# A selective-scan layer: high parts of two operands copied by ScalarE at other places, and limits and a transposition moved

### Which function is being tuned?

```
xr, gate = split(x @ W_in.T);  xr = xr + t_emb
xc = silu(conv4(xr) + b);      xn = layernorm(xc)
B, C, dt = split(xn @ W_xproj.T);  dt = tanh(dt @ W_dt.T + b_dt) * 0.01
Ad = 1 - dt * tanh(A_log);     Bd = B * min(norm(xn), 1)
h  = clip(h * Ad + Bd * xt, -10, 10);   yt = C . h        # step by step
out = x + ((y + D * xn) * silu(gate)) @ W_out.T
```

### What was edited?

The high part of `wd` is copied by ScalarE (`high_coefs`, two activations of 128 x 256 elements) in the place of one copy on VectorE; VectorE keeps the low part (`low_coefs`), behind the seventh pair of updates, and the limits come behind the eighth. The reciprocal moves from `input_coefs` to `decays`. In odd tiles `turn_coefs` stands behind the last quarter of the output product. The copy of xn's high part is taken from behind the sum of squares and put behind `copy_out`; GpSimd's low part goes behind the first convolution.

```diff
                         project_out(2, T, j, c)
-                        turn_coefs(U, j, c)
+                        if j == 0:
+                            turn_coefs(U, j, c)
                         project_out(3, T, j, c)
+                        if j == 1:
+                            turn_coefs(U, j, c)
...
-            def square_and_high(U, p):
+            def square(U, p):
                 act.wait_ge(xn_done, U + 1)
                 act.wait_ge(nmin_done, U)
                 act.wait_ge(ssq_done, U + 1)
                 nc.scalar.activation(xhi[:].bitcast(F32), xn[p][:], ACT.Square, accum_out=nsq[:]).then_inc(nsq_done, 1)
+
+            def high_part(U, p):
                 act.wait_ge(nsq_done, U + 1)
                 nc.scalar.activation(xhi[:], xn[p][:], ACT.Copy).then_inc(hi_done, 1)
...
+            def high_coefs(U, j, c):
+                bank, _ = bank_use(f"sm.{j}", c)
+                act.wait_ge(coef_step, 8 * U + 8)
+                wdf = wd[:].rearrange("p t q h n c -> p (t q) h n c")
+                bqn = wb[bank][:, 2 * P:3 * P].rearrange("p (a n) -> p a n", n=2 * NB)
+                bqd = bqn.unsqueeze(2).to_broadcast([P, 2 * TS, 2, 2 * NB])
+                nc.scalar.activation(wdf[:, :, :, :, 0], bqd, ACT.Copy).then_inc(wd_high, 1)
+                nc.scalar.activation(wdf[:, :, :, :, 1], bqd, ACT.Copy).then_inc(wd_high, 1)
...
-                        square_and_high(U, 1 - j)
+                        square(U, 1 - j)
                         tanh_dt(U, j, c)
                         expand(U)
                         scale_taps(f"xrB.{j}", q + 1, f, c)
                         copy_out(T, j, j, c)
+                        high_part(U, 1 - j)
                         silu_gate(0, T, j, c)
+                        high_coefs(U, j, c)
                         copy_coefs(0, U, j, c)
...
                         skip_term(U, 1 - j, j, c)
+                        convolve(f"xrA.{j}", q, f, c)
                         low_part(U, 1 - j)
-                        convolve(f"xrA.{j}", q, f, c)
                         add_residual(T, j, j, c)
...
                     nc.vector.tensor_tensor(pp[p][:, :, t], prev, adv[:, :, t], ALU.mult).then_inc(coef_step, 1)
+                dve.wait_ge(coef_step, n0 + 6)
+                nc.vector.reciprocal(ip[:], pp[p][:].rearrange("p g t -> p (g t)")).then_inc(coef_step, 1)
...
-            def limits_and_wd(U, p, j, c):
+            def low_coefs(U, j, c):
...
+                dve.wait_ge(wd_high, 2 * U + 2)
+                nc.vector.tensor_tensor(wdf[:, :, :, :, 2], bqn.unsqueeze(2).to_broadcast([P, 2 * TS, 2, 2 * NB]),
+                                        wdf[:, :, :, :, 0].bitcast(F32), ALU.subtract).then_inc(bank_free[bank], 1)
+
+            def limits(U, p):
+
                 nc.vector.tensor_scalar(lim[p][:, 0, :], ip[:], CLIP, None, ALU.mult)
                 nc.vector.tensor_scalar(lim[p][:, 1, :], ip[:], -CLIP, None, ALU.mult)
                 nc.vector.tensor_copy(pcar[:], pp[p][:, :, TS - 1]).then_inc(coef_done, 1)
-                dve.wait_ge(coef_step, n0 + 8)
-                wdf = wd[:].rearrange("p t q h n c -> p (t q) h n c")
-                bqn = bq.rearrange("p (a n) -> p a n", n=2 * NB)
-                nc.vector.tensor_copy(wdf[:, :, :, :, 0:2], bqn.unsqueeze(2).unsqueeze(4).to_broadcast([P, 2 * TS, 2, 2 * NB, 2]))\
-                    .then_inc(coef_step, 1)
...
                             if m == 6:
-                                limits_and_wd(U, 1 - j, j, c)
+                                low_coefs(U, j, c)
+                            if m == 7:
+                                limits(U, 1 - j)
```

More of the change, by code:

```diff
@@ L202, in build @@
         coef_step = sem("coef_step")
+        wd_high = sem("wd_high")
         coef_done = sem("coef_done")
@@ L702, in _ @@
             normalise(0, 0)
-            square_and_high(0, 0)
+            square(0, 0)
+            high_part(0, 0)
             act.wait_ge(wg_loaded, 16)
@@ L712, in _ @@
             scale_taps("xrB.1", 1, 1, None)
+            high_coefs(0, 1, None)
             copy_coefs(0, 0, 1, None)
@@ L896, in decays @@
                 dve.wait_ge(coef_done, U)
-                n0 = 9 * U
+                n0 = 8 * U
                 ad = ps[:, 3 * P:3 * P + ITEMS]
@@ L913, in input_coefs @@
                 ps = wb[bank]
-                n0 = 9 * U
-                dve.wait_ge(coef_step, n0 + 6)
-                nc.vector.reciprocal(ip[:], pp[p][:].rearrange("p g t -> p (g t)")).then_inc(coef_step, 1)
+                n0 = 8 * U
                 bank_c = ps[:, P:2 * P].rearrange("p (g b t) -> p g b t", g=NG, t=TS)
@@ L926, in input_coefs @@
                                         ALU.mult).then_inc(coef_step, 1)
-            def limits_and_wd(U, p, j, c):
+            def low_coefs(U, j, c):
                 bank, _ = bank_use(f"sm.{j}", c)
                 bq = wb[bank][:, 2 * P:3 * P]
-                n0 = 9 * U
+                wdf = wd[:].rearrange("p t q h n c -> p (t q) h n c")
+                bqn = bq.rearrange("p (a n) -> p a n", n=2 * NB)
+                dve.wait_ge(wd_high, 2 * U + 2)
+                nc.vector.tensor_tensor(wdf[:, :, :, :, 2], bqn.unsqueeze(2).to_broadcast([P, 2 * TS, 2, 2 * NB]),
+                                        wdf[:, :, :, :, 0].bitcast(F32), ALU.subtract).then_inc(bank_free[bank], 1)
+            def limits(U, p):
                 nc.vector.tensor_scalar(lim[p][:, 0, :], ip[:], CLIP, None, ALU.mult)
@@ L935, in limits_and_wd @@
                 nc.vector.tensor_copy(pcar[:], pp[p][:, :, TS - 1]).then_inc(coef_done, 1)
-                dve.wait_ge(coef_step, n0 + 8)
-                wdf = wd[:].rearrange("p t q h n c -> p (t q) h n c")
-                bqn = bq.rearrange("p (a n) -> p a n", n=2 * NB)
-                nc.vector.tensor_copy(wdf[:, :, :, :, 0:2], bqn.unsqueeze(2).unsqueeze(4).to_broadcast([P, 2 * TS, 2, 2 * NB, 2]))\
-                    .then_inc(coef_step, 1)
-                dve.wait_ge(coef_step, n0 + 9)
-                nc.vector.tensor_tensor(wdf[:, :, :, :, 2], bqn.unsqueeze(2).to_broadcast([P, 2 * TS, 2, 2 * NB]),
-                                        wdf[:, :, :, :, 0].bitcast(F32), ALU.subtract).then_inc(bank_free[bank], 1)
             def update(T, i, p, first=False):
@@ L1016, in _ @@
             input_coefs(0, 0, 1, None)
-            limits_and_wd(0, 0, 1, None)
+            low_coefs(0, 1, None)
+            limits(0, 0)
             dve.wait_ge(wg_parts, 1)
```

### What does the profiler show before the change?

How to read it: one execution, slowest core, us unless ns; L and a number is a source line. 1 busy time by engine, 2 the same in 40 slices (tenths; PEclk the granted TensorE clock), 3 DMA queues, 4 the chain that set the end, 5 groups by cost and what they waited for, 6 DMA issues and landing times.

```text
span 5075.4 us, 99018 instructions
## 1 busy us (share of the span) xinstructions
PE 4670.5 (92%) x28275; PEld 2946.4 (58%) x28275; DVE 3709.1 (73%) x5042; ACT 2973.0 (59%) x7734; POOL 3258.5 (64%) x2739
## 2 busy tenths in 40 slices
PE   5999999999999999999999999999999999999998
PEld 4555555555555655555555556556555555555555
DVE  3777777777777777777777777777777777777776
ACT  5556655655665565566556556655655665565564
POOL 4666666666666666666666666666666666666665
PEclk7999999999999999999999999999999999999999
DMA  2221212112212212212122122122122221221221
GB/s 94 70 71 64 68 66 72 66 66 70 70 64 69 73 62 70 71 65 68 65 73 66 67 71 69 64 69 74 61 68 70 68 67 65 72 66 66 71 69 61
DMA packets 283228, 348.16 MB, mean 69 GB/s; under 512 B 74560, under 2 KB 141120, under 8 KB 283088
## 3 DMA queue, kind: packets, MB, share of 16 engines
q1 hardware_dynamic: 283216, 348.02, 20.5%
HBM read 111.01 MB, written 33.82 MB: 29 GB/s over the span
## 4 chain that ended last, share of the span: by engine, by line
PE 47%; ACT 20%; SPq 13%; issue 8%; DVE 6%; DMA 2%; POOL 1%; ACTq 0%; DVEq 0%; POOLq 0%
PE wb L370 9%; PE wb L404 9%; PE wb L471 9%; SPq L289 8%; PE py L452 7%; ACT later L603 6%; SPq L282 4%; PE px L440 3%; PE wb L391 3%; ACT later L584 3%; DVE st L958 2%; ACT tap L603 2%; ACT sg L650 2%; PE wb L426 2%; PE wb L382 2%
## 5 line engine op out<-in xcount | busy, mean ns | idle before, releaser
L958 DVE CUSTOM_DVE_ANT_0 st<-px,st,lim 128x1024 f32<-128x1024 f32 x2032 | 2635.1, 1338 | 807.0 <-PE px L440 418.5
L370 PE MATMUL wb<-xt,win 128*128 128x256 f32 x4192 | 998.3, 387 | 13.0 <-ACT later L603 11.6
L773 POOL TENSOR_TENSOR tap<-tap,later 128x512 f32<-128x512 f32 x786 | 965.2, 1228 | 51.4 <-ACT later L603 10.2
L452 PE MATMUL py<-st,lhc 128*32 128x512 f32 x8208 | 987.4, 599 | 9.7 <-DVE yt_lo L973 9.7
L370 PEld LDWEIGHTS wb<-xt,win 128*128 128x128 f32 x4192 | 770.9, 191 | 135.1 <-issue 32.2
L782 POOL TENSOR_TENSOR nmean<-sums 128x1 f32<-128x1 f32 x129 | 25.1, 195 | 1066.7 <-ACT xn L619 1066.7
L603 ACT ACTIVATE later<-wb,wc 128x256 f32<-128x256 f32 x1572 | 644.6, 498 | 0.0
L686 ACT ACTIVATE cf<-wb 128x512 fp32r<-128x512 f32 x258 | 153.7, 596 | 696.0 <-PE wb L426 695.2
L440 PE MATMUL px<-stack,cf 32*128 32x512 f32 x4096 | 515.7, 493 | 4.5
L663 ACT ACTIVATE sg<-wb 128x512 f32<-128x512 f32 x256 | 153.0, 598 | 588.6 <-PE wb L404 588.6
L404 PE MATMUL wb<-wg_hi,xg_hi 128*128 128x512 f32 x1024 | 463.2, 452 | 32.5 <-ACT xn L657 32.5
(11 more groups left out here) (106 smaller groups left out, 7313.3 us busy)
## 6 DMA issues: line engine op xcount, KB each, us to landing
stack<-xhi SPq DMA_DIRECT2D x2064, 64.0 KB, 1.9
stack<-xn SPq DMA_DIRECT2D x2064, 32.0 KB, 1.8
xt<-in_xT SPq DMA_DIRECT2D x66, 512.0 KB, 4.0
res<-in_xtok SPq DMA_DIRECT2D x129, 256.0 KB, 2.5
out<-res SPq DMA_DIRECT2D x129, 256.0 KB, 2.2
sg<-in_xT SPq DMA_DIRECT2D x128, 256.0 KB, 3.0
win<-in_w_in SPq DMA_DIRECT2D x1, 2048.0 KB, 7.9
st<-in_w_out SPq DMA_DIRECT2D x1, 2048.0 KB, 12.7
```

Source lines behind the costliest of these rows:

```text
L370: mm = nc.tensor.matmul(wb[bank][:, part * CH:(part + 1) * CH], win[:, kd, blk * P:(blk + 1) * P], xt[:, kd, :], start=(kd == 0), stop=(kd ...
L452: mm = nc.tensor.matmul(py[g * BSET:(g + 1) * BSET, h * HALF:(h + 1) * HALF], lhc[p][:, g, t, :], state(t, g)[:, h * HALF:(h + 1) * HALF], ...
L773: nc.gpsimd.tensor_tensor(acc, acc, later[q % 2][tap - 1][:, :, :, 0:n].rearrange("p k n x -> p (k n) x"), ALU.add)\
L958: nc.vector._custom_dve(ADD_SAT, out=state(t, g), in0=px[i % 2][:], in1=before, s0=lim[p][:, 0, col:col + 1], s1=lim[p][:, 1, col:col + 1] ...
```

### What were the times without the change?

| what | before |
|---|---|
| time, median of 3 runs | 5072.37 us (5071.86 to 5078.44) |
| profiled execution, its own time | 5077.22 us |
| its span | 5075.4 us |
| granted TensorE clock, mean | 0.981 |
| TensorE matmul busy | 4670.5 us (92%) |
| VectorE busy | 3709.1 us (73%) |
| ScalarE busy | 2973.0 us (59%) |
| GpSimd busy | 3258.5 us (64%) |
| chain that ended last: TensorE, ScalarE, SyncE's queue | 47%, 20%, 13% |
| transfers into `stack` (from `xhi`, from `xn`) | 2064 and 2064; 1.9 and 1.8 us from issue to landing |

### Faster or slower?

The kernel now needs 14.6% more time.

The changed kernel takes 5816.44 us (median of 4 runs, 5814.62 to 5817.39) against 5072.11 us: 1.1464 times the time before, 95% interval 1.1444 to 1.1484. That is 744 us slower, and 26 us more than the top of the predicted range.

What follows compares the result with a forecast made beforehand. The prediction took a ring through ScalarE and SyncE's transfer queue as the limit: 43.0 us odd plus 44.3 us even make 87.3 us a pair, 64 pairs 5587 us, with 119 us outside about 5700 us; range 5560 to 5790 us.

Steps and rivals of the forecast that it cites:

- The ring: Steady loop: squared-deviation pass waits for all 32 transfers, whose queue waits for the high-part copy; a pair takes 87.3 us.
- not TensorE: Steady loop: the limit was said to lie in ScalarE and SyncE's transfer queue and not in TensorE.
- The slack of a quarter microsecond: Kernel before: the next pass starts within a quarter microsecond of the last landing, so there is hardly any slack.
- The start moves by some 9 us, and only 2.8 us of waiting can absorb it: SyncE's queue: first issue comes some 9 us later; only about 2.8 us of waiting inside the twelve high issues can absorb it.
- ScalarE gains almost nothing ahead of it: ScalarE, before the moved copy: almost no gain, since the expansion waits for GpSimd's norm, which ran beside the copy.
- What the change takes away lies beside the ring: TensorE's wait for the expanded operand, 206.0 us, and about 1.4 us per odd tile can't shorten the ring.
- a ring that doesn't close: Rival: transfers have overlooked slack, the removed waits are the net effect, about 4850 us; faster by over 0.2% got 0.04.
- its two waits: Waits the change removes: TensorE's for the expanded operand, 206.0 us in all, and about 1.4 us in each odd tile.
- Odd tile 43.0 us: Pass to last tap copy 19.1, output copy 0.6, high part 1.1, 32 issues 19.8, store 0.5, landing 1.9 us.
- Even tile 44.3 us: Odd tile's 43.0 us, minus 1.1 for no second SiLU pass, plus 2.0 waiting for the product, 0.4 for the load.
- The term of ScalarE from the pass to the output copy: Even tile, ScalarE: 19.1 us to the last tap copy, minus 1.1 for SiLU, plus 2.0 waiting for the product.
- The queue's part: Even tile, high-part copy's end to next pass: 32 issues 19.8, store 0.5, landing 1.9, next chunk's load 0.4 us.

### Why was the prediction right in direction and mechanism, and 2% too low in size?

The main cause is the new place of the copy of xn's high part. With that copy and GpSimd's low part put back, and all else of the change kept, the kernel took 4943.9 us, 2.6% less than before the change; with the copy and the low part moved alone, it took 5956.3 us. The changed kernel took 5816.44 us. The low part, which is made from the high one, moved with it in both runs; but SyncE's queue waits for the copy alone (2711.0 us in all in the changed kernel, 1322.3 us before), and for the low part nowhere.

- **The ring.** The prediction said that the limit is a ring: the squared-deviation pass, ScalarE's work up to the high-part copy, SyncE's 32 issues, the landing, the next pass. Right for the changed kernel. The pass waits 832.0 us for landings in 127 tiles (120.8 us in 90 before), and with four issues of 32 left out the time fell by 217 us to 5599.15 us, though those four come behind everything that the next spread waits for. For the kernel before, "not TensorE" isn't shown: TensorE was 47% of the chain that ended last there, and with the copy at its old place the rest of the change gained 131 us. The slack of a quarter microsecond in the tile looked at was misread too: the last issue began at about 2543.7 there and landed some 1.8 us later, 0.8 us ahead of the pass.
- **The start moves by some 9 us, and only 2.8 us of waiting can absorb it.** Right. Read tile by tile from the two traces, the queue's first issue came 12.6 us behind the pass in even tiles before and 23.0 us after, in odd tiles 13.6 and 20.8 us, 8.8 us later in the mean. The twelve high issues took 7.72 us in the place of 10.28: 2.6 us were absorbed.
- **ScalarE gains almost nothing ahead of it.** Right. From the sum of squares to the scaling by the norm it takes 2.34 us after (2520.90 to 2523.24), with 1.06 us of idling for the norm on GpSimd where the copy had been, and took 2.38 us before (2517.76 to 2520.14). The copy had cost nothing there.
- **What the change takes away lies beside the ring.** Right for the larger part: TensorE's wait for the expanded operand went from 206.0 us to 4.1 us, and the kernel became slower all the same. Where the ring is relaxed, by putting the copy back, the rest of the change is worth 131 us (4943.9 us, against 5074.98 us of the kernel before in those runs). The prediction's time for a ring that doesn't close, about 4850 us, doesn't follow from its two waits: 5072 less 206 less 64 times 1.4 is about 4777. In odd tiles the turn of the coefficients behind the product did shorten the ring itself: the output copy waits for nothing there, where in the kernel with the move alone it waited 2.03 us, 130 us in 64 tiles. The prediction left this wait out of its 43.0 us for the odd tile without saying so, and its words that these savings can't shorten the ring are wrong on this one.
- **Odd tile 43.0 us.** Measured 43.0 (2556.94 to 2599.92). The parts agree within 0.3 us: 20.5 us from the pass to the end of the high-part copy where 20.8 was predicted, and 22.5 us from there where 22.2 was.
- **Even tile 44.3 us: the step that failed.** Measured 45.8. The term of ScalarE from the pass to the output copy was taken from the kernel before, where TensorE held ScalarE up only at the product: 19.1 - 1.1 + 2.0 = 20.0 us. It measured 21.16 (2511.16 to 2532.32). Before the contraction that comes ahead of the output product TensorE now idles 4.77 us, waiting for what stands behind the delayed pass; the granted clock fell from 1.00 to 0.64 and 0.51 in two stretches of 4 us, the second about the lower of its two levels, 1.2 of 2.4 GHz, and the contraction took 3.64 us where 1.92 is usual. So TensorE, off the ring by the prediction, joined it in even tiles. This is shown: with TensorE kept busy through the wait by repeating transpositions, the contraction took 1.92 us, the term 19.5 us and the even tile 44.1 us, near the 44.3 predicted. The kernel then took 5748.14 us, 68 us or 1.07 us per pair less: the even tiles gained 1.6 us in the mean and the odd ones lost 0.5. The Trainium skill's page "TensorE: Matmul & The Clock Gate" (Part 1, "What's actually happening") says that the clock gate's default is the throttled state and that activity releases it; the trace agrees, with 0.51 behind 4.77 us of idling and 1.00 in the next stretch, with TensorE at work again.
- **The queue's part.** From the end of the high-part copy to the next pass the even tile took 23.1 us (2533.87 to 2556.94), where the prediction had 22.6: the small gaps between the issue groups, the chunk's load, the store and the pass were left out. In sum the average tile is 44.50 us (from the expanded operand's first transposition at 96.4 to its last at 5792.7, over 128) where 43.65 was predicted; 0.85 times 128 is 109 of the 116 us between the predicted 5700 us and the measured time.

The range, 5560 to 5790 us, was too narrow above for a sum that took an engine's pace from a kernel in which that engine hardly waited: TensorE's mean granted clock was 0.981 before and 0.935 after.

What the queue costs here is its issues: they follow each other by 0.62 us (7.48 us for twelve), and the 32 of the even tile take 20.2 us (7.72, 7.48, 2.47 and 2.49), while the packets took 17.9% of the 16 DMA engines' span. The Trainium skill's page "DMA: Bandwidth & Descriptors" ("Issuing engines are not separate DMA queues") says that starting transfers from several engines saves only the issuing time; no run here shows it.

### What carries over to other kernels?

A copy that releases a long queue of transfers can be on the critical path even where its own engine loses nothing by doing it later: count from its end over the issues and the landing to the next reuse of the buffer, and compare with the period. Before moving work out of a busy stretch, look whether that stretch also waits there for another engine; here the copy had run at no cost beside GpSimd's norm. When a new limit makes TensorE wait, look at the granted clock behind that wait, and price the matmuls there at the lower level where it falls.

### What did the runs show of the hardware that was not expected?

TensorE's added work can shorten a kernel that doesn't wait for TensorE's throughput: 2048 superfluous transpositions took 68 us off 5816 us, because 16 matmuls behind an idle time took 1.92 us in the place of 3.64. Elsewhere a contraction behind 2.29 us of idling took 3.46 us (with four transfers left out of each tile), and one behind 1.29 us took 1.92 us (with the transpositions repeated). The length of the idle time alone doesn't tell which: in the changed kernel a spread and the contraction behind it ran at the full pace after 2.67 us of idling.

```profile
2545.65 0.50 PE L441 MATMUL px<-stack,cf 32*128 32x512 f32 x4 [2.67 <-DMA stack<-xn]
2546.08 1.92 PE L453 MATMUL py<-st,lhc 128*32 128x512 f32 x16
```
